# Attention in a one-core block: the row of negated maxima goes by four small DMAs instead of a turn on TensorE, and the sums by DMA and their bank move

**Trace summary.** The page is one execution under the profiler, slowest core; times in us unless marked ns, Lnnn a source line. Parts: engine busy times, 40 slices in busy tenths (PEclk is TensorE's granted clock), DMA queues, the critical chain, the costliest instruction groups (busy, mean ns, idle before and its releaser), DMA issues. The chain is left out here.

```text
span 1479.6 us, 20134 instructions
## 1 busy us (share of the span) xinstructions
PE 1413.4 (96%) x7580; PEld 918.9 (62%) x7580; DVE 861.6 (58%) x1356; ACT 711.7 (48%) x1292; POOL 785.1 (53%) x253
## 2 busy tenths in 40 slices
PE   7999999999899999999999999999999995979899
PEld 6678888888664555555555555555555432767677
DVE  5343433433486777787777778777877403455442
ACT  4222222222275666666666667666766673331211
POOL 5000000000087898889889888988988853222332
PEclk9999999999999999999999999999999997989999
DMA  8377576575456765776686677667766534210020
GB/s 274 110 240 226 172 220 197 181 238 179 163 139 162 183 169 154 171 183 174 161 183 169 168 172 185 175 155 172 180 169 156 115 86 147 85 58 1 29 86 29
DMA packets 102069, 230.03 MB, mean 155 GB/s; under 512 B 9889, under 2 KB 42913, under 8 KB 88546
## 3 DMA queue, kind: packets, MB, share of 16 engines
q1 hardware_dynamic: 92914, 162.86, 37.3%
q0 software_dynamic: 9072, 66.06, 20.1%
HBM read 102.14 MB, written 53.61 MB: 105 GB/s over the span
## 5 line engine op out<-in xcount | busy, mean ns | idle before, releaser
L740 DVE TENSOR_REDUCE parts<-pass 128x1 f32<-128x512 f32 x952 | 580.5, 681 | 182.1 <-PE pass L649 180.6
L779 POOL TENSOR_TENSOR pool_sum<-prob,pool_sum 128x2048 f32<-128x2048 f32 x124 | 577.3, 4656 | 30.4 <-ACT prob L811 21.2
L811 ACT ACTIVATE prob<-score 128x512 f32<-128x512 f32 x993 | 502.6, 626 | 122.7 <-PE score L670 122.0
L670 PE MATMUL score<-q,keys 97*128 97x512 f32 x993 | 406.2, 412 | 2.9 <-PEq L86 2.5
L649 PE MATMUL pass<-keys,q 96*128 96x512 f32 x952 | 379.6, 399 | 0.0
L776 POOL TENSOR_TENSOR pool_sum<-prob 128x2048 f32<-128x2048 f32 x16 | 73.0, 4562 | 463.3 <-ACT prob L811 463.3
L670 PEld LDWEIGHTS score<-q,keys 97*128 97x128 f32 x993 | 187.7, 189 | 153.3 <-issue 82.4
L683 PE MATMUL out_ps<-prob,vh 128*32 128x512 f32 x2048 | 244.4, 601 | 3.7 <-ACT prob L811 3.7
L649 PEld LDWEIGHTS pass<-keys,q 96*128 96x128 f32 x952 | 181.9, 191 | 28.7 <-issue 2.7
L251 ACT ACTIVATE khi<-proj,bk_sb 128x512 fp32r<-128x512 f32 x64 | 44.1, 690 | 217.7 <-PE proj L401 217.7
L683 PEld LDWEIGHTS out_ps<-prob,vh 128*32 128x32 f32 x2048 | 55.3, 109 | 125.3 <-issue 95.2
(11 more groups left out here) (202 smaller groups left out, 1366.8 us busy)
## 6 DMA issues: line engine op xcount, KB each, us to landing
dma_sum<-prob POOLq DMA_DIRECT2D x63, 1024.0 KB, 8.1
keys<-keys_high SPq DMA_DIRECT2D x112, 256.0 KB, 4.7
keys_high<-khi SPq DMA_DIRECT2D x16, 1024.0 KB, 4.4
keys_low<-klo SPq DMA_DIRECT2D x16, 1024.0 KB, 7.8
values<-o_part SPq DMA_DIRECT2D x16, 1024.0 KB, 8.8
vh<-values SPq DMA_DIRECT2D x32, 512.0 KB, 7.6
o_part<-in_ctxT SPq DMA_DIRECT2D x15, 1024.0 KB, 10.9
keys<-keys_low SPq DMA_DIRECT2D x56, 256.0 KB, 4.2
```

What stands on the lines that cost most here:

```text
L670: pe.matmul(score_bank(h, k)[:, :], keys[0:KM, u, k * P:(k + 1) * P], q2[0:KM, u, :], start=True, stop=True).then_inc(score_ready, 1)
L740: dve.tensor_reduce(parts[:, n % C, n // C:n // C + 1], pass1[n % UNIT_BANKS][:, :], AX.X, ALU.max).then_inc(part_done, 1)
L779: pool.tensor_tensor(total, four(q), total, ALU.add).then_inc(pool_added, 1)
L811: act.activation(prob[:, k % SLOTS, :], score_bank(h, k)[:, :], ACT.Exp, scale=1.0 / math.sqrt(HD)).then_inc(exp_done, 1)
```

**Starting point.**

| | us |
|---|---|
| time, median of 3 runs | 1480.64 (1479.3 to 1482.27) |
| time of the profiled execution | 1481.34 |
| span of the profiled execution | 1479.6 |
| PE busy in the span | 1413.4 (96%) |
| DVE busy | 861.6 (58%) |
| ACT busy | 711.7 (48%) |
| POOL busy | 785.1 (53%) |
| PE busy in one stretch of a head, 505 to 556 us | 50.04 of 51.00 |
| POOL busy in the same stretch | 43.58 of 51.00 |

**Reference program.**

```python
x = x + xattn(_layernorm(x), ctx, ctx, ...)   # x: 512 x 512, ctx: 8192 x 512
# in xattn, for each of the 16 heads:
scores = einsum('bhqd,bhkd->bhqk', q, k) / sqrt(32)
attn = softmax(scores, axis=-1)
out = einsum('bhqk,bhkd->bhqd', attn, v)
...
x = x + linear_attention(_layernorm(x), ...)
x = x + experts_top2(_layernorm(x), ...)
```

**Modification.** The reduction over a head's partial maxima now writes negated maxima into a tile `low`. SyncE moves its four columns by four DMAs, each from 128 partitions x 1 element to 128 elements of row 96 of the query stack. The first score of a head waits for these DMAs. The turn on TensorE and the copy on ScalarE are gone, but for head 0, where the stage before does them. The quads summed by DMA are 3, 6, 9 and 12 (before: 4, 7, 10 and 13); GpSimd has as many as before, and in the last head one fewer, which goes to TensorE. The bank in which the denominators are joined is that of unit 18 (before: 20), so unit 22 now waits for the copy out of it.

```diff
-DEN_AT, TURN_AT = 12, 58
+DEN_AT = 12
...
-OWNER = "BBBBDBBDBBDBBDPP"
-LAST_OWNER = "BBBBDBBDPPDPPPPP"
+OWNER = "BBBDBBDBBDBBDBPP"
+LAST_OWNER = "BBBDBBDPPDPPPPPP"
...
+        low = sb("low", [P, C], F32R)
...
-            return pass1[UNIT_BANKS - 1] if h >= H - 2 else pass1[(DEN_AT + AHEAD) % UNIT_BANKS]
-
-        TURN_UNIT = (TURN_AT + AHEAD) % UNITS
-        turn_bank = pass1[TURN_UNIT % UNIT_BANKS]
+            return pass1[UNIT_BANKS - 1] if h >= H - 2 else pass1[DEN_UNIT % UNIT_BANKS]
+
+        DEN_UNIT = DEN_AT + AHEAD - 2
...
+            def move_row(h):
+
+                sp.wait_ge(part_done, PARTS * (h + 1))
+                for t in range(C):
+                    sp.dma_start(q2[KS:KM, h % 2, t * P:(t + 1) * P].bitcast(F32), low[:, t:t + 1].bitcast(F32)).then_inc(row_in, 16)
...
                 for c in range(LOADS):
+                    if h < H - 1 and c == LOADS - 1:
+                        move_row(h + 1)
                     if h < H - 2:
                         sp.wait_ge(score_ready, KT * h + (c + 1) * KT // LOADS)
                         load_keys(h + 2, u, c)
...
-                if n == TURN_UNIT + UNIT_BANKS:
-                    pe.wait_ge(turn_copied, h)
-                if h > 1 and n == DEN_AT + AHEAD + UNIT_BANKS:
+                if h > 1 and n == DEN_UNIT + UNIT_BANKS:
                     pe.wait_ge(den_evac, h - 1)
...
-            def turn(h):
-
-                pe.wait_ge(part_done, PARTS * (h + 1) + (TURN_UNIT + 1 if h < H - 1 else 0))
-                for t in range(C):
-                    m = pe.matmul(turn_bank[0:1, t * P:(t + 1) * P], mx[:, t:t + 1], ident[:, :], start=True, stop=True)
-                m.then_inc(turned, 1)
...
-                    pe.wait_ge(turn_copied, h + 1)
+                    if h:
+                        pe.wait_ge(row_in, 16 * C * h)
+                    else:
+                        pe.wait_ge(turn_copied, 1)
...
                 if h < H - 2:
-                    pe.wait_ge(part_done, PARTS * (h + 2) + DEN_AT + AHEAD + 1)
+                    pe.wait_ge(part_done, PARTS * (h + 2) + DEN_UNIT + 1)
...
-                    if k == TURN_AT and h < H - 1:
-                        turn(h + 1)
...
-                    dve.wait_ge(turned, h)
-                    dve.tensor_reduce(mx[:, :], parts[:, :, :], AX.X, ALU.max).then_inc(part_done, 1)
+                    if h > 1:
+                        dve.wait_ge(row_in, 16 * C * (h - 1))
+                    dve.tensor_reduce(low[:, :], parts[:, :, :], AX.X, ALU.max, negate=True).then_inc(part_done, 1)
...
-            def copy_turn(h):
-                act.wait_ge(turned, h + 1)
-                act.activation(q2[KS:KM, h % 2, :], turn_bank[0:1, 0:S], ACT.Copy, scale=-1.0).then_inc(turn_copied, 1)
...
-                    if k == TURN_AT and h < H - 1:
-                        copy_turn(h + 1)
```

More of the change, by code:

```diff
@@ L556, in attend @@
         pool_added, dma_added = sem("pool_added"), sem("dma_added")
+        row_in = sem("row_in")
         den_fed, den_done, o_evac, den_evac, den_stored = sem("den_fed"), sem("den_done"), sem("o_evac"), sem("den_evac"), [sem("den_stored0"), sem("den_stored1")]
```

**Forecast.** TensorE, busy 50.04 of 51.00 us in a head, was taken as the bound; -12.7 - 9.5 + 0.9 + 1.5 + 3 = -16.8 us gave 1464 us, range 1456 to 1485.

**After the run.** Change in run time: -1.6%.

The change made the kernel faster: 1456.84 us (median, 1455.72 to 1459.34) against 1481.03 us (1479.30 to 1482.27) for the kernel before in the same comparison, a ratio of 0.984 with a 95% interval of 0.9823 to 0.9856. The profiled execution took 1456.13 us, its span is 25.2 us shorter.

A forecast was written before the change was run, and what follows sets the result against it.

The forecast's parts named there:

- The turn: Between two heads: the turn leaves TensorE's queue, saving 0.85 us in each of 15 heads, 12.7 us.
- The wait for the sums: Ahead of the denominators: the last DMA sum comes about 4.6 us earlier, ending all 9.5 us of wait.
- The row: Before a head's first score: the row lands with 0.9 us left; 0.2 us stall in 15 heads, 3 us.
- The strongest way to a slower time: Small DMAs queue behind large sums, land 2.5 us late, 37 us over 15 heads, 1498 us; slower 0.16.
- The small costs: Unit 22 waits for the bank's copy, 1.5 us; one more quad on TensorE in the last head, 0.9 us.

**Why the prediction was right, and where its steps failed.**

**The main cause.** The kernel got 24.2 us faster because two things that TensorE waited on or did in each head went away together: the turn of a head's score maxima into a row, 12.8 us over heads 0 to 14, and most of the wait for the sums that DMAs add up, 11.2 us at the place of the denominators (tile 12 of a head's 64), 1.7 of which were a stretch at half clock behind one such wait. They are not two separate gains. With the row moved by DMA and everything else as before, the kernel took 1489.8 us, 8.6 us longer than before, because the first score of a head waited 19.7 us in all for the row, and TensorE ran at a granted clock of 0.50 for a while in three heads whose start was late: the last tile of a head and the tile of the last values after it took 31.1 us more. With the new quads (the groups of slots that DMAs add are 3, 6, 9 and 12 instead of 4, 7, 10 and 13) and the new bank, and the turn kept, it took 1469.8 us, 11.4 us less. The two alone would add up to -2.8 us; together they gave -24.2 us.

What joins them is the third of a head's four sums, 1 MB added by DMA: with the old quads it is issued 3.8 us before the maxima are ready and lands about 5 us after them, so the small DMAs of the row go out beside it and are complete 5.9 us after the maxima, when the score is due some 4.7 us after them. With the new quads that sum is issued 6.5 us before the maxima, lands 3.1 us after, and the row is complete at 4.0 us. With the row by DMA at the old quads and the third sum left out, the wait for the row was gone, the row's DMAs landed in 2.0 us instead of 3.6, and the kernel took 1469.9 us. With the first sum left out instead, as many bytes, it took 1478.1 us and 7.4 us of wait stayed; there the third sum landed 3.5 us after the maxima and the row was complete at 4.8 us.

**The turn, forecast 12.7 us.** Right. The forecast took the gap that the turn added to one head, times 15. The gap between the last weight load of the burst of value matmuls and the next score's fell from 1.69 to 0.84 us, 12.8 us over 15 heads, and as much, within 0.2 us, in each run that moved the row by DMA. ScalarE's copy of the row, which the forecast put off the path, went too; three tiles after the turn, where the score follows ScalarE, each of these runs took 1.3 us less.

**The wait for the sums, forecast 9.5 us.** The size was near, the reasoning was not. The forecast took the idle time of the matmuls, 9.5 us, and said that a sum that comes 4.6 us earlier ends all of it. The last sum is issued only about 2.7 us earlier against the maxima (3.7 instead of 6.35 us after them), it takes 10 us to land and not the 8.1 of the median of all four, and a shorter head needs it sooner. So 8.8 us of waits of the weight loads stayed, of 22.3. The stretch still lost 11.2 us, since 1.7 of them were a half-speed clock in the kernel before, and another 1.9 are the bank's: with the old bank put back alone the stretch took that much more. Without these two, 7.6 us are left of the 9.5. With the turn kept, the new quads and bank ended the wait, and the stretch lost 14.1 us.

**The row, forecast 3 us of stall.** This was the step that failed, though the outcome hid it. The forecast put the row's arrival 3.85 us after the maxima (measured 4.0) and left 0.9 us of slack; then it allowed for a collision with the sums without asking where each sum is in flight. It treated the move of the quads as a matter of the denominators alone. The stall was 0.3 us because that move lets the third sum land before the row is due, and 25 us without it. That the time, 1456.8 us, came out inside the range of 1456 to 1485 was luck as far as this step goes: the forecast gave no reason why the sums would be out of the row's way. The strongest way to a slower time that the forecast named, small DMAs that land late beside the large sums, is what happens with the old quads; the price there was 1.7 us in a head, not 2.5.

The Trainium skill, in "DMA: Bandwidth & Descriptors", section "Queues, rings and completion order", says that each DMA engine takes turns between the queues it has work for, a whole packet at a time. The runs agree in direction, as the row's DMAs landed in 3.6 us beside a sum and in 2.0 us without; that the packets of the two queues alternate is not shown by them.

**The small costs, forecast 1.5 and 0.9 us.** The forecast was for a wait of unit 22, the matmul that uses the borrowed bank next, and for one more quad on TensorE in the last head. Unit 22 waits 2.0 us in all, near the forecast, and the quad took 0.9 us. But from the start of the last head to the end the kernel takes 305.4 us instead of 307.2: a stretch of 3.4 us at half clock at that head's start is gone, 1.5 us in the tile where it stood, and the work behind the heads, which the change does not touch, took about 1 us less.

**The sum.** A gain of 16.8 us was forecast and 24.2 measured. The difference is the stall that did not come (2.7 us), the denominators (1.7) and the last head with what follows (2.7); the rest is within the spread of single runs, 3.6 us. So only the first of the three has to do with a mechanism that the forecast weighed; the half clock, which is in the other two, it did not have.

**What stays open.** The loop through the last sum (denominators, scores, GpSimd's adds, the issue, 10 us of landing, the next denominators) was my first theory for why the row by DMA, with the old quads and bank, would not pay. It is not the reason: with the row by DMA and no third sum, only 3.1 of the turn's 12.8 us came back at the denominators. But in the kernel after that wait is still there in 9 of 14 heads, and whether another place for the last sum would end it was not tried. The bank is worth 2.2 us by the medians, in which the intervals overlap; over heads 0 to 14 it gave 1.9 us at the denominators and took 2.0 at unit 22. Why leaving out the first sum lets the third land sooner stays open as well.

**What to carry to other kernels.**

Before a small transfer replaces work on an engine, look up what large transfers are in flight between the moment it can start and the moment it is needed; an estimate from its landing time alone holds only if that stretch is free. When a change has two parts, ask whether one part moves the time at which the other part's resource is busy: here one part alone cost 8.6 us and together they saved 24.2. An idle time of weight loads overstates what can be had, since matmuls ahead still run for part of it and some 0.3 us stand there without any wait; 22.3 us of such waits were worth about 12.4 us, the 14.1 that the stretch lost with the turn kept less 1.7 of half clock.

**What the runs showed of the hardware that was not expected.**

A wait of TensorE can cost more than its length, when the granted clock falls with it. In the kernel before, TensorE's weight loads waited 3.8 us (its matmuls 2.9) for the sums of head 0, up to 464.24 us; just behind it, and once at the start of the last head, the granted clock was 0.50, the 1.2 GHz level. The windows of the kernel before (busy time of each engine, then the granted clock, DMA share and GB/s):

```profile
464.50:467.50 3.00, 3.00 (x17) 0.65 (x12) 0.00 (x0) 0.00 (x0) 2.50 (x1) 0.50 0.00 0
1174.60:1177.60 3.00, 3.00 (x17) 0.64 (x10) 0.00 (x0) 0.82 (x3) 0.00 (x0) 0.50 1.07 218
```

The same places in the kernel after, at full clock, and the kernel with the row by DMA at the old quads and bank, around the end of its longest wait for the row, 4.1 us, which ended at about 453.3 us:

```profile
464.00:468.00 4.00, 4.00 (x17) 3.06 (x18) 3.30 (x6) 3.94 (x8) 2.34 (x2) 1.00 0.33 86
1149.00:1177.00 28.00, 26.99 (x170) 11.36 (x173) 0.00 (x0) 22.35 (x45) 23.70 (x7) 1.00 0.38 103
```

```profile
452.00:458.00 6.00, 4.69 (x16) 2.84 (x20) 2.77 (x4) 2.39 (x4) 3.28 (x2) 0.50 1.03 216
```

In the kernel before, 3.4 us at half clock are worth 1.7 us of work. In the last kernel the clock also fell behind two shorter waits for the row, of 1.5 and 1.9 us, which ended at 764.3 and 972.4 us, and not behind one of 2.3 us, which ended at 920.5 (granted clock 1.00 from 915 to 930 us). What made the clock fall in the one case and not in the other was not found; nor was what made it fall at the start of the last head in the kernel before.

Transfers of single elements within the chip were cheap with no large sum beside them: in the kernel with the row by DMA and no third sum, 128 elements of 4 bytes took 0.60 us to issue and 2.0 us to land, as a 64 KB transfer within the chip did in the kernel before (0.59 and 2.0 us).
